# First stage of a four-block network: another order of the turn, and another layout of the stack in DRAM

**Profile.** One profiled execution on the slowest core, in us unless ns is written; L12 is line 12 of the kernel. 1 busy time (PEld: TensorE's weight loads), 2 busy tenths in 40 slices (PEclk: granted clock), 3 DMA queues, 4 the chain that ended last, 5 costly groups with the idle time before them and its releaser, 6 DMA issues. The chain is left out here.

```text
span 2048.1 us, 55032 instructions; the slowest of 8 cores (2028.4 to 2048.1 us)
## 1 busy us (share of the span) xinstructions
PE 1712.4 (84%) x23836; PEld 1277.6 (62%) x23836; DVE 1440.2 (70%) x2397; ACT 843.8 (41%) x1306; POOL 521.5 (25%) x384
## 2 busy tenths in 40 slices
PE   5788888888888888768878779999585899999976
PEld 4667777777777777657778777877473233333333
DVE  5656666656666565469999975777767569999927
ACT  4333333333333333232222226455172357777761
POOL 3112222222221111037787753343300000000000
PEclk8999999999999999988999999999786569999988
DMA  7323423333333333120000000000025412322100
GB/s 181 58 53 56 66 58 59 64 53 64 64 63 57 54 54 54 29 88 1 1 1 1 1 19 1 1 1 1 1 109 151 85 20 46 54 40 41 20 1 11
DMA packets 121152, 91.22 MB, mean 45 GB/s; under 512 B 12856, under 2 KB 112832, under 8 KB 119360
## 3 DMA queue, kind: packets, MB, share of 16 engines
q1 hardware_dynamic: 120624, 86.81, 21.9%
q10 hardware_dynamic: 288, 0.89, 0.2%
HBM read 58.29 MB, written 29.10 MB: 43 GB/s over the span
## 5 line engine op out<-in xcount | busy, mean ns | idle before, releaser
L2049 DVE TENSOR_REDUCE soft_pm<-soft_ring 128x1 f32<-128x1024 f32 x256 | 310.5, 1223 | 64.6 <-PE soft_ring L2103 62.4
L2038 ACT ACTIVATE soft_pk<-soft_ring 128x1024 f32<-128x1024 f32 x256 | 260.2, 1025 | 144.7 <-PE soft_ring L2113 144.5
L581 ACT ACTIVATE tay_pk<-tay_sc 128x1024 f32<-128x1024 f32 x64 | 65.6, 1025 | 408.7 <-PE tay_ob L110 401.9
L377 POOL TENSOR_TENSOR tay_ka<-tay_lin 128x2048 f32<-128x2048 f32 x32 | 125.8, 3931 | 367.8 <-PE tay_jn L722 349.4
L2139 PE MATMUL soft_acc<-soft_pk,x_V 128*32 128x256 f32 x2048 | 175.6, 423 | 2.1 <-ACT soft_pk L2038 0.9
L402 DVE TENSOR_TENSOR tay_xnT_rest<-tay_ring,tay_xnT_high 128x256 fp32r<-128x256 f32 x32 | 13.6, 424 | 172.8 <-ACT tay_xnT_high L527 172.7
L110 PE MATMUL tay_jn<-tay_vt,tay_ka 128*32 128x65 f32 x3968 | 82.9, 221 | 39.6 <-DVE tay_S L476 22.9
L110 PE MATMUL tay_ob<-tay_vt,tay_pk 128*32 128x65 f32 x4096 | 84.3, 241 | 33.8 <-issue 33.7
L110 PEld LDWEIGHTS tay_jn<-tay_vt,tay_ka 128*32 128x32 f32 x3968 | 73.6, 110 | 57.2 <-issue 49.4
L2282 POOL MEMSET moe_before<- 128x64 f32 x1 | 0.2, 151 | 424.5 <-POOLq L2169 424.5
L101 PE MATMUL ffn_y<-f_wdT_high,ffn_hqT_high 128*128 128x256 f32 x192 | 67.6, 352 | 47.4 <-DVE ffn_hqT_rest L1093 46.8
(11 more groups left out here) (457 smaller groups left out, 4893.5 us busy)
## 6 DMA issues: line engine op xcount, KB each, us to landing
tay_stack<-pieces_of_qk SPq DMA_DIRECT2D x128, 128.0 KB, 4.4
soft_k<-k SPq DMA_DIRECT2D x72, 128.0 KB, 4.0
pieces_of_qk<-tay_compact_high SPq DMA_DIRECT2D x64, 128.0 KB, 2.1
pieces_of_qk<-tay_compact_rest SPq DMA_DIRECT2D x64, 128.0 KB, 2.0
tay_stack<-pieces_of_qk SPq DMA_DIRECT2D x128, 64.0 KB, 3.5
k<-pj_parts SPq DMA_DIRECT2D x16, 512.0 KB, 3.3
x_X<-in_x SPq DMA_DIRECT2D x3, 1024.0 KB, 15.2
soft_q<-q SPq DMA_DIRECT2D x93, 32.0 KB, 3.7
```

Of the source, the lines that this page charges most:

```text
L377: pool.tensor_tensor(ka[n % 2][:, :, :].rearrange("p h (d i) -> p h d i", i=F), lin[n % 3][:, 1, :, 0:F].unsqueeze(2).to_broadcast([P, H, ...
L581: act.activation(pk[:, half, :, :], sc[:, :, :], ACT.Square, bias=1.0).then_inc(squared, 1)
L2038: act.activation(pk[:, t % 2, 2 * half:2 * half + 2, :], ring[:, SLOT["sc", t, half], :, :], ACT.Exp).then_inc(exp_done, 1)
L2049: dve.tensor_reduce(pm[h % 2][:, qt, kb:kb + 1], ring[:, SLOT["max", h, qt, kb], :, :], axis=AX.XY, op=ALU.max).then_inc(max_done, 1)
```

**Timings so far.**

| | before |
|---|---|
| time, median of 3 runs | 2077.65 us (2045.78 to 2115.94) |
| profiled execution | 2049.76 us, span 2048.1 us on its slowest core |
| TensorE matmul busy | 1712.4 us, 84% of the span |
| VectorE, ScalarE, GpSimd busy | 70%, 41%, 25% |
| TensorE busy from 300 to 700 us (first stage) | 342.4 us of 400 |
| granted TensorE clock, four stretches of 100 us there | 0.94 to 0.98 |

**Task.**

```python
def taylor_exp(x):                       # x: (b, h, l, 16)
    x2 = (x[..., :, None] * x[..., None, :]).reshape(*x.shape[:-1], f * f) / r2
    return jnp.concatenate([ones, x / rrd, x2 / rd], axis=-1)
...
def step(carry, xs):                     # chunks of 128 rows
    S, z = carry
    qi, ki, vi = xs
    attn = jnp.einsum('bhid,bhjd->bhij', qi, ki) * mask
    num = jnp.einsum('bhij,bhje->bhie', attn, vi) + jnp.einsum('bhid,bhde->bhie', qi, S)
    den = attn.sum(-1) + jnp.einsum('bhid,bhd->bhi', qi, z)
    yi = num / (den[..., None] + EPS)
    S = S + jnp.einsum('bhjd,bhje->bhde', ki, vi)
    z = z + ki.sum(2)
    return ((S, z), yi)
...
x = x + _L0_attn_ref(_layernorm(x), Wq, Wk, Wv, Wo)   # 4096 x 256
x = x + _L0_ffn_ref(...)                              # fp4 feed-forward
x = x + _L1_attn_ref(...)                             # state-space block
x = x + _L1_ffn_ref(...)                              # softmax attention and experts
```

**Change tried.** It reorders the steps of a turn on TensorE and ScalarE (`TURN`) and on VectorE (`STEPS`): the transposes of x and of the compact parts come first, each half of the next tile's scores comes behind the outputs and the join of this tile's half, and on VectorE the state's addition precedes the mask. The stack's image in DRAM gets the index order pair, row, part, head pair, so that what one partition fetches is contiguous. The stores become eight a tile in place of four, half the size each; the fetches stay eight.

```diff
-    STORES, LOADS = 4, 4 * ROW_TILES
+    STORES, LOADS = 4 * KC, 4 * ROW_TILES
...
-        TURN = [("sc", 1, 0), ("xT", 3, 0), ("p", -1, 0), ("c", 2, 0), ("out", 0, 0), ("jn", 0, 0), ("a", 1, 0),
-                ("sc", 1, 1), ("a", 1, 1), ("out", 0, 1), ("jn", 0, 1), ("a", 1, 2), ("a", 1, 3), ("bq", 2, 0),
-                ("jn", 0, 2), ("qk", 3, 0), ("v", 3, 0), ("yT", 0, 0), ("v", 3, 1), ("yT", 0, 1)]
+        TURN = [("xT", 3, 0), ("c", 2, 0), ("p", -1, 0), ("out", 0, 0), ("jn", 0, 0), ("sc", 1, 0), ("a", 1, 0),
+                ("a", 1, 1), ("out", 0, 1), ("jn", 0, 1), ("sc", 1, 1), ("a", 1, 2), ("a", 1, 3), ("jn", 0, 2),
+                ("bq", 2, 0), ("qk", 3, 0), ("v", 3, 0), ("yT", 0, 0), ("v", 3, 1), ("yT", 0, 1)]
...
-                    def store(which, half, t):
-                        rows = b[which * H * F:(which + 1) * H * F].rearrange("(c p) t -> p c t", p=P)
-                        sp.dma_start(rows, t[:, half, :, :].bitcast(F32)).then_inc(compact_out, 16)
-
-                    def fetch(r, s, first, count, to):
+                    def store(pair, w, t):
+                        for c in range(KC):
+                            some = slice(c * (P // (2 * F)), (c + 1) * (P // (2 * F)))
+                            sp.dma_start(b[pair, :, w, some, :].rearrange("q h t -> h q t"),
+                                         t[:, w, c, :].bitcast(F32)).then_inc(compact_out, 16)
+
+                    def fetch(r, s, to, rows):
                         row = r * HALF_ROWS + s * F
-                        rows = b[first * H * F:(first + count) * H * F].rearrange("(q r f) t -> r f q t", r=2, f=F)
-                        sp.dma_start(to[row:row + F].bitcast(F32), rows[r]).then_inc(stack_in, 16)
+                        sp.dma_start(to[row:row + F].bitcast(F32), rows).then_inc(stack_in, 16)
...
-                    store(Q_HIGH, 0, compact.high)
-                    store(K_HIGH, 1, compact.high)
+                    store(0, 0, compact.high)
+                    store(1, 1, compact.high)
...
-                    store(Q_REST, 0, compact.rest)
-                    store(K_REST, 1, compact.rest)
+                    store(0, 1, compact.rest)
+                    store(1, 0, compact.rest)
...
                     for r in range(ROW_TILES):
-                        fetch(r, 0, Q_HIGH, 1, stack[:, 0, :, :])
-                        fetch(r, 0, K_HIGH, 1, stack[:, 1, :, :])
-                        fetch(r, 1, Q_HIGH, 2, both)
-                        fetch(r, 2, Q_REST, 2, both)
+                        of = slice(r * F, r * F + F)
+                        for s in range(2):
+                            fetch(r, 0, stack[:, s, :, :], b[s, of, s, :, :])
+                            fetch(r, 1 + s, stack[:, :, :, :], b[s, of, :, :, :])
...
-                STEPS = [(products, 1, ()), (rest_of_x, 3, ()), (add, -1, ()), (rest_of_compact, 2, ()),
-                         (scale, 0, (0,)), (keep_causal, 1, (0,)), (add_state, 0, (0,)), (norm, 4, ()),
-                         (scale, 0, (1,)), (keep_causal, 1, (1,)), (add_state, 0, (1,)), (add_state, 0, (2,)),
+                STEPS = [(rest_of_x, 3, ()), (rest_of_compact, 2, ()), (products, 1, ()), (add, -1, ()),
+                         (scale, 0, (0,)), (add_state, 0, (0,)), (keep_causal, 1, (0,)), (norm, 4, ()),
+                         (scale, 0, (1,)), (add_state, 0, (1,)), (keep_causal, 1, (1,)), (add_state, 0, (2,)),
                          (last_products, 3, ()), (rest_of_y, 0, (0,)), (rest_of_y, 0, (1,))]
...
-    pieces_of_qk = nc.dram_tensor("pieces_of_qk", (2, 4 * H * F, P), F32, kind="Internal").ap()
+    pieces_of_qk = nc.dram_tensor("pieces_of_qk", (2, 2, 2 * F, 2, H // 2, P), F32, kind="Internal").ap()
```

More of the change, by code:

```diff
@@ L210, in taylor_attention @@
     ROW_TILES, HALF_ROWS = 2, 64
-    Q_HIGH, K_REST, Q_REST, K_HIGH = range(4)
-    STORES, LOADS = 4, 4 * ROW_TILES
+    STORES, LOADS = 4 * KC, 4 * ROW_TILES
     JOINS = [(0, 7), (7, 14), (14, UNITS)]
@@ L353, in stack_up @@
                         sp.wait_ge(sc_ready, 2 * n)
-                    both = stack[:, :, :, :].rearrange("p w h t -> p (w h) t")
                     for r in range(ROW_TILES):
-                        fetch(r, 0, Q_HIGH, 1, stack[:, 0, :, :])
-                        fetch(r, 0, K_HIGH, 1, stack[:, 1, :, :])
-                        fetch(r, 1, Q_HIGH, 2, both)
-                        fetch(r, 2, Q_REST, 2, both)
+                        of = slice(r * F, r * F + F)
+                        for s in range(2):
+                            fetch(r, 0, stack[:, s, :, :], b[s, of, s, :, :])
+                            fetch(r, 1 + s, stack[:, :, :, :], b[s, of, :, :, :])
                 for i in range(-3, NT + 1):
```

**Outcome.** The edit saved 4.1% of the run time.

The kernel after takes 1965.78 us, median of 4 runs (1951.73 to 1975.68), against 2064.52 us for the kernel before in the same comparison (4 runs). The ratio is 0.9591, with a 95% interval of 0.9483 to 0.9698. Ratios compare fast runs alone, which leaves out two of the four before (2077.65 and 2115.94 us), as they fell in a slower state of the chip. The profiled execution took 1951.73 us, against 2049.76 us before.

The account below looks back on a forecast made before the run. TensorE bounds the first stage. Waits of 91 us and up to 38 us of clock, less some 20 us of new small waits, give about 110 us off 2050 us: 1940 us predicted, range 1895 to 2000 us.

Parts of the forecast that it names:

- The main cause: First stage: ScalarE's early square of the next tile's scores holds moves of x and compact, delaying VectorE and TensorE; 201.3 us idle in 400.
- The three waits: TensorE in the first stage: waits for x, the division and the state all go, 2.95 us a turn, 91 us over 31.
- The clock: Second half's outputs: granted clock 0.59 after the long wait; full clock saves about 1.2 us a turn, up to 38 us.
- The new small waits: First stage: as the turn becomes denser, new small waits take some 20 us off the gain.
- wait of the projection: TensorE in the first stage: the projection's wait for the rest of y, 8.9 us in 15 turns, stays.
- The layout: Stack in DRAM: four more DMA issues a turn, but more slack than before, so nothing is counted for it.
- The feared case: Stack transfers land late, scores wait some 5 us a turn, 155 us: about 2095 us; slower by over 2%: 0.03.

**Why the prediction was right in its mechanism, and where a size was off.**

**The main cause.** ScalarE takes its work in a fixed order, and before the change the square of the next tile's scores stood ahead of the moves of the turned x and of the compact parts, while it had itself to wait for this tile's outputs. Those moves, then VectorE, then TensorE were held by it. Putting the scores back to their old place in the changed kernel, with all else kept, brought the wait back, and TensorE, whose products stand behind those moves in VectorE's new order, waited 4.6 us a turn for them: the first stage ended at 966.2 us in place of 796.7 us, and the time went to 1.0459 of the kernel before (interval 1.0396 to 1.0522), where the whole change gives 0.9591 (0.9483 to 0.9698). Moving the square alone behind those moves on ScalarE, in the kernel before, already ended the stage at 842.1 us in place of 888.2 us: half of the 91.5 us that the whole change saves there.

**The three waits.** It was said that TensorE's waits for the rest of x, for the division ahead of the second half's outputs and for the state ahead of the join, 44.3 us in 15 turns, would all go, 91 us over 31 turns. They did: none of the three is among the waits of the kernel after. The profile puts the wait ahead of the second half's outputs down to "issue", its name for idle time without a releaser. That it was the late division is borne out too: in the kernel before the division ends at 516.26 us and the outputs start at 516.36 us, and with the square alone moved, the wait went.

**The clock.** It was said that the second half's outputs, behind the long wait, ran at a granted clock of 0.59 and would get up to 38 us back. In the kernel after the granted clock is 1.00 from 200 to 750 us, where stretches of the kernel before had 0.94 to 0.98, and TensorE is busy 21.5 us a turn (366.3 us in 17.0 turns) in place of 22.8 us (342.4 us in 15.0 turns). That is 1.3 us a turn, 40 us over 31 turns. The lower clock was there and it went, but that the size came out so near is partly luck, since two errors nearly cancel. One turn's row was taken for all: of the 15 turns from 300 to 700 us four ran these 128 matmuls at 1.00 already, and the mean over the 15 was 2.79 us against 1.83 us at full clock, 30 us over 31 turns. And the lower clock went on into the rest of the half's outputs and into the join, which was not counted: all 144 matmuls of the outputs took 4.10 us in one turn, against 2.74 us for the first half's at 1.00.

**The new small waits.** This is the term that was mis-sized: 20 us were taken off for them. The kernel after stops 21.7 us in 17 turns, 1.28 us a turn, nearly all of it inside matmul groups, where the kernel before had some 0.33 us under the same name, "issue", once the division's 20.0 us are left out. The difference is 0.94 us a turn, 29 us over 31 turns. The sum of 91 and 40 us less 29 us and 2 us of a slightly longer wait of the projection is 100 us, where the prediction had 110 us; the first stage ended 91.5 us earlier (median core), and the profiled executions differ by 98.0 us. The forecast of 1940 us was 12 us below the profiled execution's 1951.73 us, and of that the small waits are 9 us. The median of the four runs, 1965.78 us, is another 14 us above the profiled execution, which was the fastest of the four. It is inside the forecast's range of 1895 to 2000 us.

**What the prediction didn't see.** The scores' later place does more than take the square out of the way. The stack of scores' operands is fetched again as soon as the second half's scores are made. With the scores early in the turn the fetch runs beside the second half's outputs and their join. In the kernel before it did so too, but with 1.8 us of TensorE's stops beside it in 400 us, behind TensorE's waits and mostly at a lower clock. With only the square moved those waits were gone, and 23.9 us of stops began beside the fetch; all stops came to 29.5 us in 400 us (mean of the cores). Holding the fetch back behind that join cut them to 16.6 us, but then the scores at the head of the turn waited 1.0 us a turn for the stack; how much of the cut is the fetch's place and how much this wait, the runs do not separate. Adding the state ahead of the mask as well left the stage's end at 826.4 us, since the scores' wait for the stack grew to 1.5 us. In the kernel after the fetch starts behind the join, at 515.27 us in one turn, and the next scores start at 530.88 us, so no scores wait; with that order and the old layout in DRAM the stage ended at 803.1 us. The orders of ScalarE, VectorE and TensorE pay together; the scores moved with VectorE's old order gained only 23.7 us of the 91.5 us, as the last join then waited 1.6 us for the state and the projection 1.25 us for the rest of y.

**The layout.** It was counted as nothing. With the old layout in the changed kernel the ratio was 0.968 (0.963 to 0.973), about 18 us by the ratios, and the stage ended 6.4 us later. The intervals overlap, so whether the contiguous rows give some us stays open. The feared case, a stack that lands late and makes the kernel slower, did not come: a transfer landed in 3.9 us at the median, 4.4 us before.

**What to carry to other kernels.**

On an engine with a fixed order, look at what stands behind its longest wait, even where that engine is busy only 41% of the time: the move that feeds the bound engine may be there. Move the waiting step to where its buffer is already free, and then look again at what each of the other engines does first, since moving the scores without VectorE's order gave a quarter of the gain, and moving the square alone half of it. When the bound engine is freed, look for losses that its waits had hidden: here its stops went from 0.33 us a turn to 1.28 us, and to 2 us where the stack's transfers ran beside its densest groups.

**What the runs showed of the hardware that was not expected.**

**Stops within groups, tied to the fetch of instructions.** Here are the stops in one turn of the kernel after, from TensorE's timeline (start, duration, engine, instruction, idle time before it).

```profile
506.70 0.77 PE L110 MATMUL tay_jn<-tay_vt,tay_ka 128*32 128x65 f32 x37 [0.67 <-issue]
507.41 0.66 PE L675 MATMUL tay_sc<-tay_stack 48*128 48x128 f32 x8
508.00 1.09 PE L663 MATMUL tay_ring<-all_ident,tay_qa 128*128 128x128 f32 x8
509.02 1.13 PE L110 MATMUL tay_ob<-tay_vt,tay_pk 128*32 128x65 f32 x64
509.97 0.34 PE L110 MATMUL tay_ob<-tay_S,tay_qaT 128*32 128x65 f32 x9
510.63 0.95 PE L110 MATMUL tay_ob<-tay_S,tay_qaT 128*32 128x65 f32 x52 [0.33 <-issue]
511.40 0.38 PE L110 MATMUL tay_ob<-tay_SB,tay_qbT 128*32 128x260 f32 x1
511.40 0.23 PE L110 MATMUL tay_ob<-tay_S,tay_qaT 128*32 128x65 f32 x3
511.46 1.05 PE L110 MATMUL tay_ob<-tay_SB,tay_qbT 128*32 128x260 f32 x15
512.28 1.03 PE L110 MATMUL tay_jn<-tay_vt,tay_ka 128*32 128x65 f32 x56
514.53 0.66 PE L675 MATMUL tay_sc<-tay_stack 48*128 48x128 f32 x8 [1.22 <-issue]
```

From the first stop to the second there are 37 + 8 + 8 + 64 + 9 = 126 matmuls and about as many weight loads, some 252 instructions beside the waits, in 3.9 us; from the second to the third 52 + 1 + 3 + 15 + 56 = 127 matmuls, in 3.9 us again. The page's queue named "instruction" moves 3.11 MB in 190 packets, 16 KB each. The Trainium skill, "Runtime: NRT & Kernel Launch", section "Instruction fetch mechanics", states that an engine's instructions are refilled in blocks of 16 KiB, 256 instructions, and that crossing a block is mostly hidden. The trace agrees with the block, but not with "mostly hidden" for these groups: a stop is 0.2 to 1.4 us here, and with the square alone moved, which leaves the stack's transfers beside them, up to 3.2 us. Where TensorE waits more, it does agree: in the same groups of the kernel before, behind its waits and mostly at a lower granted clock, the stops are 5.0 us in 400 us, against 21.7 us here.

That the stops are the fetch of instructions is borne out by the times of that queue's packets. From 300 to 700 us of the kernel after it has 73 packets, and each of the 27 stops ends 1.2 to 1.6 us behind the end of the last packet. With the square alone moved, the stop of 2.87 us ahead of 548.29 us ends 1.84 us behind a packet that took 1.87 us beside the stack's transfers, where the median packet of the kernel after took 1.04 us. What the stops would be without any transfers was not tried.

**GpSimd behind VectorE.** In the kernel after, a product of the weight quantization on GpSimd starts beside VectorE's products of the queries. Its rows are first those of the kernel before, then of the kernel after (count, then shortest, median and longest ns).

```profile
L802 POOL TENSOR_TENSOR tay_piece<-tay_piece,tay_inv x13: 510/619/620, 302.3 to 622.8; 128x256 f32<-128x256 f32 x11, 128x192 f32<-128x192 f32 x2
```

```profile
L801 POOL TENSOR_TENSOR tay_piece<-tay_piece,tay_inv x11: 2430/2539/2542, 314.6 to 549.8; 128x256 f32<-128x256 f32 x9, 128x192 f32<-128x192 f32 x2
```

It takes 2539 ns in place of 619 ns, while VectorE's own 2.23 us do not grow (2.28 us before). The Trainium skill, "SBUF — State Buffer", section "SBUF: two separate sides", states that the port pair which VectorE and GpSimd share is locked for a whole instruction, for a VectorE operation with two inputs in SBUF against a GpSimd operation that reads SBUF. The trace agrees: in one turn of the kernel after GpSimd's operation starts at 526.70 us and ends at 529.24 us, 0.47 us behind VectorE's, which runs from 526.54 to 528.77 us. GpSimd isn't on the path here, and TensorE has no wait for it.
